# A six-stage mixture-of-experts network: the choice kept in row order, slots found by pairs of experts, gathers seven experts ahead, and one set of semaphores for each kind of stage

### What is the reference?

```python
x = x + 0.5 * L0_ffn(ln(x))      # 32 experts, 8 chosen for each token
x = x + L0_attn(ln(x))           # gated, in chunks of 32
x = x + 0.5 * L0_ffn(ln(x))
x = x + 0.5 * L1_ffn(ln(x))      # 8 experts, 1 chosen
x = x + L1_attn(ln(x))           # retention
x = x + 0.5 * L1_ffn(ln(x))

# L0_ffn: E, K, H, I, SI = 32, 8, 128, 64, 256; CAP = 256
scores = sigmoid(x @ router_weight.T)
_, idx = top_k(scores + bias, K)
w = scores[idx] / (sum + 1e-20) * 2.5
pos = number of earlier rows that chose the same expert      # kept if pos < CAP
buf[expert * CAP + pos] = x[token]
g, u = split(buf @ gate_up_proj)
ye = (silu(min(g, 7)) * clip(u, -7, 7)) @ down_proj
routed = segment_sum(ye * w, token)
shared = (silu(x @ shared_gate.T) * (x @ shared_up.T)) @ shared_down.T
```

### Which lines change?

In the routed stages:

- The choice is written by VectorE as `picked`, in row order (tile, expert). ScalarE copies it into `chosen` (expert, tile), and GpSimd takes its shifted copy from `picked`.
- The copy of the counts, the copy of `before` and the first `reach` move up between the operations on the last piece's weights.
- Slots are looked up for two experts at a time (16 pairs) where it was four (8 sets). Four pairs come early, as two sets did; four more come behind each of the steps 0, 1 and 2, where two sets came ahead of each.
- GpSimd gathers seven experts before the first addition, and then one expert seven ahead, where it was six and six.

In all stages: the semaphores of a kind of stage are allocated once and raised to one in the prologue, ahead of use; SyncE clears and raises them again within a stage between two of the same kind. No stage raises its own ahead of a barrier or clears them at its end with another; one clear and one barrier stand at the end of the program.

```diff
-    def block(self):
-        nc = self.m.nc
-        engines = (nc.sync, nc.scalar, nc.vector, nc.tensor, nc.gpsimd)
-        for n, handle in enumerate(self.handles):
-            engines[n % len(engines)].sem_inc(handle, ONE)
-        nc.all_engine_barrier()
-        return nc.Block()
...
 def stage(m, name, kind):
     with ExitStack() as ctx:
-        s = Stage(m, name, ctx)
-        yield s
-        m.nc.clear_and_free_semaphores(s.handles + s.from_zero)
-        m.nc.all_engine_barrier()
+        yield Stage(m, name, kind, ctx)
...
+    def set_again(self, engine):
+        for handle in self.handles:
+            engine.sem_clear(handle)
+        self.set_to_one(engine)
...
+        PAIRS_EARLY = 4
+        PAIRS_BESIDE = {n: range(PAIRS_EARLY * (n + 1), PAIRS_EARLY * (n + 2)) for n in range(3)}
...
# vector, routing
-                    nc.vector.tensor_tensor(picked, rest[:], biased[:], ALU.is_lt).then_inc(chosen_ready, 1)
+                    nc.vector.tensor_tensor(picked[:, at, :], rest[:], biased[:], ALU.is_lt).then_inc(picked_ready, 1)
...
                     chained(nc.vector.tensor_reduce(total[:], rest[:], AX, ALU.add))
+                    if n == PIECES - 1:
+                        dve.wait_ge(counts_summed, ONE + 1)
+                        nc.vector.tensor_scalar(tile_count[:], count_bank, 1.0, None, ALU.mult).then_inc(count_ready, 1)
                     chained(nc.vector.tensor_scalar(total[:], total[:], 1e-20, None, ALU.add))
                     chained(nc.vector.reciprocal(inverse[:], total[:]))
+                    if n == PIECES - 1:
+                        dve.wait_ge(before_summed, ONE + 1)
+                        nc.vector.tensor_scalar(before[:], before_bank, 1.0, None, ALU.mult).then_inc(before_ready, 1)
+                        dve.wait_ge(before_ready, ONE + 1)
+                        reach(0)
                     nc.vector.scalar_tensor_tensor(weights[:, at, :], ...).then_inc(weights_ready, 1)
...
# vector and tensor, steps
                     if n + 1 < STEPS0:
                         activated(n + 1)
+                    for q in PAIRS_BESIDE.get(n, ()):
+                        look_up(q)
...
                 for n in range(STEPS0):
-                    for g in SETS_BESIDE.get(n, ()):
-                        look_up(g)
                     step(n)
...
# scalar
+                def spread_choice(n):
+                    act.wait_ge(picked_ready, ONE + n + 1)
+                    nc.scalar.activation(chosen[:, :, piece(n)], picked[:, piece(n), :].rearrange("p t e -> p e t"),
+                                         ACT.Copy).then_inc(chosen_ready, 1)
...
# gpsimd
+                for expert in range(LEAD):
+                    gather(expert)
+                for expert in range(E0):
+                    step = expert // 2
+                    if expert + LEAD < E0:
+                        gather(expert + LEAD)
+                    if not expert:
+                        pool.wait_ge(sum_cleared, ONE + 32)
+                    pool.wait_ge(y_ready, ONE + step + 1)
```

More of the change, by code:

```diff
@@ L98 @@
 CONSTANTS, SPANS = constant_table()
+SIGNALS = {
+    "routed_moe": (
+        "ln_stats_ready ln_step ln_root_ready small_loaded expert_loaded tails_set sum_cleared xn_ready "
+        "xt_summed xt_ready logits_summed scores_ready route picked_ready chosen_ready chosen_shifted "
+        "weights_ready rows_stored counts_summed count_ready before_summed before_ready ranks_summed "
+        "ranks_ready reached_ready found_summed late_ready index_summed spare_ready slots gt_summed "
+        "gt_ready gu_summed min_ready clip_ready weight_ready act_ready h_ready ht_summed ht_ready "
+        "y_summed y_ready y_free shared_in_summed gate_ready hidden_ready shared_summed x_updated "
+        "reloaded0 reloaded1 reloaded2 reloaded3 reloaded_odd0 reloaded_odd1 reloaded_odd2 reloaded_odd3",
+        "even_added odd_added gathered0 gathered1 gathered2 gathered3"),
+    "gated_attention": (
+        "ln_stats_ready ln_step ln_root_ready loaded xn_ready xt_summed xt_ready proj_summed squared "
+        "gate_summed z_ready mid_vector mid_scalar cumulated totalled proj_copied0 proj_copied1 "
+        "proj_copied2 proj_copied3 ss_ready0 ss_ready1 qkv_ready decayed_ready left_taken qkt_summed "
+        "qkt_ready heads_ready gates_ready decay_summed decay_ready scores_summed probs_ready state_step "
+        "pv_ready carried cross_ready o_summed o_ready o_gated o_squared o_ss_ready o_rooted o_scale "
+        "on_ready ot_summed ot_ready out_summed x_updated",
+        ""),
+    "top1_moe": (
+        "ln_stats_ready ln_step ln_root_ready small_loaded experts_loaded numbered cleared emb_scaled "
+        "xn_ready xt_summed xt_ready logits_summed logits_ready route counted xst_summed xst_ready "
+        "number_ready current_ready up_summed act_ready y_summed y_ready y_free x_updated out_stored "
+        "xs_loaded0 xs_loaded1 xs_loaded2 xs_loaded3 back_loaded0 back_loaded1 back_loaded2 back_loaded3",
+        "scattered returned0 returned1 returned2 returned3"),
+    "retention": (
+        "ln_stats_ready ln_step ln_root_ready loaded xn_ready xt_summed xt_ready q_summed k_summed "
+        "v_summed q_ready k_ready v_ready scores_summed probs_ready out_summed x_updated",
+        ""),
+}
 class Machine:
@@ L121, in __init__ @@
         self.zeros = self.sbuf("zeros", [P, 10 * P], F32)
+        self.signals = {kind: Signals(self, kind) for kind in ("routed_moe", "gated_attention", "retention")}
+        self.signals["top1_moe"] = Signals(self, "top1_moe", self.signals["gated_attention"].handles)
     def sbuf(self, name, shape, dtype, ctx=None):
@@ L128, in c, with __init__, next_stage, set_to_one @@
         return self.const[:, a:b]
+class Signals:
+    def __init__(self, m, kind, shared=()):
+        names, self.from_zero = (text.split() for text in SIGNALS[kind])
+        self.m, self.kind = m, kind
+        self.handles = [shared[n] if n < len(shared) else m.nc.alloc_semaphore(f"{kind}_{name}")
+                        for n, name in enumerate(names)]
+        self.at = dict(zip(names, self.handles))
+        self.indirect = []
+    def next_stage(self):
+        new = [self.m.nc.alloc_semaphore(f"{self.kind}_{name}{len(self.indirect)}") for name in self.from_zero]
+        self.indirect += new
+        self.at.update(zip(self.from_zero, new))
+    def set_to_one(self, engine):
+        for handle in self.handles:
+            engine.sem_inc(handle, ONE)
+    def set_again(self, engine):
+        for handle in self.handles:
+            engine.sem_clear(handle)
+        self.set_to_one(engine)
 class Stage:
-    def __init__(self, m, name, ctx):
-        self.m, self.name, self.ctx, self.handles, self.from_zero = m, name, ctx, [], []
+    def __init__(self, m, name, kind, ctx):
+        self.m, self.name, self.kind, self.ctx = m, name, kind, ctx
+        m.signals[kind].next_stage()
     def sbuf(self, name, shape, dtype=F32):
@@ L140, in sems, with stage @@
     def sems(self, names):
[L141 to L149, removed]
-    def block(self):
-        nc = self.m.nc
-        engines = (nc.sync, nc.scalar, nc.vector, nc.tensor, nc.gpsimd)
-        for n, handle in enumerate(self.handles):
-            engines[n % len(engines)].sem_inc(handle, ONE)
-        nc.all_engine_barrier()
-        return nc.Block()
+        return [self.m.signals[self.kind].at[n] for n in names.split()]
 @contextmanager
-def stage(m, name):
+def stage(m, name, kind):
     with ExitStack() as ctx:
-        s = Stage(m, name, ctx)
-        yield s
-        m.nc.clear_and_free_semaphores(s.handles + s.from_zero)
-        m.nc.all_engine_barrier()
+        yield Stage(m, name, kind, ctx)
 def next_statistics(m, group):
@@ L247, in prologue @@
     nc = m.nc
[L248 to L278, removed]
@@ L281, in routed_moe, with _ @@
-def routed_moe(m, name):
+    const_loaded, derived, *loaded = (nc.alloc_semaphore(f"prologue_{n}") for n in
+                                      ["const_loaded", "derived"] + [f"x_loaded{n}" for n in range(PIECES)])
+    with nc.Block() as block:
+        @block.sync
+        def _(sp):
+            x_dram = m.dram["x"].rearrange("(n p) h -> p n h", p=P)
+            for n in range(PIECES):
+                at = slice(PIECE * n, PIECE * n + PIECE)
+                sp.dma_start(m.x[:, at, :], x_dram[:, at, :]).then_inc(loaded[n], 16)
+                if not n:
+                    sp.dma_start(m.const[:], m.dram["const"]).then_inc(const_loaded, 16)
+            m.signals["retention"].set_to_one(sp)
+        @block.scalar
+        def _(act):
+            m.signals["gated_attention"].set_to_one(act)
+        @block.gpsimd
+        def _(pool):
+            m.signals["routed_moe"].set_to_one(pool)
+        @block.vector
+        def _(dve):
+            nc.vector.memset(m.zeros[:], 0.0).then_inc(derived, 1)
+            nc.vector.memset(m.ones_bf[:], 1.0).then_inc(derived, 1)
```

(155 more changed lines are left out.)

37 lines of the change are left out of this document (14 added, 23 removed).

### What does the profiler show before the change?

How to read it: one execution, slowest core, us unless ns; L and a number is a source line. 1 busy time by engine, 2 the same in 40 slices (tenths; PEclk the granted TensorE clock), 3 DMA queues, 4 the chain that set the end, 5 groups by cost and what they waited for, 6 DMA issues and landing times. The chain is left out here.

```text
span 1284.7 us, 24031 instructions
## 1 busy us (share of the span) xinstructions
PE 775.8 (60%) x8372; PEld 623.5 (49%) x8372; DVE 577.3 (45%) x1723; ACT 347.2 (27%) x891; POOL 592.1 (46%) x580
## 2 busy tenths in 40 slices
PE   2456755607779998463676564050699286605893
PEld 2435645504446666362465453050678265605882
DVE  6733322255546665785432221750244456502443
ACT  1111211105823333330121111010455142103552
POOL 0268888830056665004688888107344101073342
PEclk9999977757889999755588777555799788557997
DMA  7843333370000000087233333771111201811115
GB/s 221 204 100 47 46 46 46 42 147 11 1 3 0 0 0 2 0 218 187 39 47 46 47 46 44 204 154 53 52 56 53 80 7 43 188 51 51 57 55 147
DMA packets 126824, 91.28 MB, mean 71 GB/s; under 512 B 18736, under 2 KB 119344, under 8 KB 126128
## 3 DMA queue, kind: packets, MB, share of 16 engines
q1 hardware_dynamic: 97584, 62.21, 19.1%
q0 software_dynamic: 29184, 28.37, 12.6%
HBM read 50.82 MB, written 39.72 MB: 70 GB/s over the span
## 5 line engine op out<-in xcount | busy, mean ns | idle before, releaser
L759 POOL DMA_INDIRECT sum<-s_y,s_index x128 | 204.6, 1599 | 51.0 <-issue 35.1
L736 POOL DMA_INDIRECT s_got<-dispatch,s_index x128 | 127.7, 997 | 51.1 <-issue 37.2
L1403 POOL DMA_INDIRECT token_out<-s_y,s_number x80 | 77.3, 967 | 129.1 <-DVE s_y L1495 129.1
L1596 PE MATMUL banks<-s_xs_t,s_current 128*128 128x128 f32 x640 | 96.1, 297 | 18.0 <-ACT s_xs_t L1524 17.6
L1395 POOL DMA_INDIRECT sorted_in<-s_tokens,s_slot x64 | 62.8, 981 | 85.6 <-DVE s_ended L1465 66.7
L1479 DVE TENSOR_SCALAR s_current<-s_experts 128x1157 f32 x80 | 65.4, 818 | 75.7 <-PE banks L1596 35.1
L1596 PEld LDWEIGHTS banks<-s_xs_t,s_current 128*128 128x128 f32 x640 | 82.2, 201 | 32.7 <-ACT s_xs_t L1524 29.7
L1531 ACT ACTIVATE s_h_t<-banks,s_current 128x128 f32<-128x128 f32 x320 | 90.6, 371 | 4.7 <-PE banks L1596 4.7
L498 DVE TENSOR_TENSOR s_y<-banks,s_weight 128x512 f32<-128x512 f32 x32 | 22.1, 692 | 151.2 <-POOLq L756 131.4
L1609 PE MATMUL banks<-s_current,s_h_t 128*128 128x128 f32 x640 | 84.8, 275 | 2.2 <-DVE s_y L1495 2.2
L1590 PE MATMUL banks<-const,s_xs 128*128 128x128 f32 x80 | 23.3, 291 | 100.6 <-DMA s_xs<-sorted_in 100.1
(11 more groups left out here) (243 smaller groups left out, 1792.1 us busy)
## 6 DMA issues: line engine op xcount, KB each, us to landing
s_experts<-in_L_ffn_experts SPq DMA_DIRECT2D x2, 4116.0 KB, 14.1
sum<-zeros SPq DMA_DIRECT2D x4, 2048.0 KB, 14.0
sorted_in<-s_empty SPq DMA_DIRECT2D x2, 2580.0 KB, 27.7
s_xs<-sorted_in SPq DMA_DIRECT2D x80, 64.5 KB, 1.8
s_gate_up<-in_L_ffn_gate_up SPq DMA_DIRECT2D x2, 2048.0 KB, 9.9
dispatch<-s_xn SPq DMA_DIRECT2D x8, 512.0 KB, 9.4
s_down<-in_L_ffn_down SPq DMA_DIRECT2D x4, 1024.0 KB, 11.5
s_xn<-sum SPq DMA_DIRECT2D x8, 512.0 KB, 6.3
```

The source lines that it names most:

```text
L736: pool.indirect_dma_start(got[:, u, HALVES * expert + k, :], None, dispatch, bass.IndirectOffsetOnAxis(ap=index[:, n:n + 1], axis=0)).then ...
L759: pool.indirect_dma_start(sums[expert], bass.IndirectOffsetOnAxis(ap=index[:, c:c + 1], axis=0), y[:, step % 2, HALVES * expert + k, :], N ...
L1403: pool.indirect_dma_start(dram["token_out"], bass.IndirectOffsetOnAxis(ap=number[:, n:n + 1], axis=0), y[:, n % RING, :], None).then_inc(r ...
L1596: last = nc.tensor.matmul(up_banks[u % RING][:, P * c:P * c + P], current[:, u % RING, P * c:P * c + P], xs_t[:, u % RING, :], start=True, ...
```

### What were the times without the change?

| | |
|---|---|
| time, median of 3 runs | 1286.08 us (1284.67 to 1287.05) |
| profiled execution | 1286.49 us |
| its span | 1284.7 us |
| PE busy | 775.8 us (60%) |
| DVE busy | 577.3 us (45%) |
| ACT busy | 347.2 us (27%) |
| POOL busy | 592.1 us (46%) |

### Did it help?

The kernel now needs 2.6% less time.

| | before | after |
|---|---|---|
| time, median of 4 runs each | 1286.54 us | 1251.54 us (1250.85 to 1252.52) |
| ratio, 95% interval | | 0.9737 (0.9723 to 0.975) |
| profiled execution, its span | 1286.49, 1284.7 us | 1251.1, 1249.3 us |
| busy: PE, DVE, ACT, POOL | 775.8, 577.3, 347.2, 592.1 us | 779.4, 574.7, 351.2, 591.8 us |

The engines are as busy as before; what went is idle time.

A forecast was written before the change was run, and what follows sets the result against it. GpSimd was taken to set the pace in routed stages. Per stage 4 + 6.5 - 3 = 7.5 us, 15 us for two, plus 8 us for barriers: 23 us less, 1263 us, range 1252 to 1275.

The forecast's parts named there:

- That GpSimd sets the pace in the routed stages: Routed stages, once gathers begin: GpSimd runs gathers and additions with 0.3 us of issue between, its one long gap 6.47 us.
- Stage boundaries: Between stages: without raising, clearing and one or two barriers, 1.5 us off each of five boundaries; 8 us in all.
- First gather 4 us sooner: Start of each routed stage: row-order choice saves about 3.5 us, ScalarE's copy returns 0.6, a pair's index comes 1 us sooner.
- The wait for the first y: GpSimd's 6.47 us gap per routed stage closes: two more gathers fill 2.5 us, y skips about 5.4 us of look-ups.
- 3 us given back in each stage for late slots: Ninth expert's slots, behind step 0 and next h: 5.3 us chain plus 2 us look-up against 3.8 us of additions.
- The rival, starvation at the steps 0 to 2 and a first gather held by the store: Routed stages: late slots cost 5 us or more a step, weights' store still delays first gather; about 1293 us; slower: 0.03.

### Why was the prediction right in direction and 12 us short?

The main cause of the outcome has two halves. The waits between the stages: with the new handling of the semaphores alone the kernel took 1272.3 us, 13.6 us less than before. And GpSimd's idle time in the two routed stages, 21 us: the first gather starts 5.4 us sooner in each, and the stretch from it to the last addition is 6.1 and 4.1 us shorter. The time, 1251.5 us, lies 12 us under the forecast of 1263 us and half a us outside its range.

- **That GpSimd sets the pace in the routed stages: held.** Its busy time did not change (592.1 and 591.8 us). From the first gather to the last addition it stood idle for 5.6 and 4.3 us less, and that stretch is 6.1 and 4.1 us shorter.
- **Stage boundaries, 8 us forecast, 13.6 us measured: the step that failed most.** The forecast took 1.5 us off each of five boundaries, a little at the prologue, and set a larger clear at the end against it. VectorE's wait fell by 2.2 us on average at the five (from 1.7 to 3.0 us to 0.3 us) and by 2.4 us behind the prologue, and the clear at the end grew from 0.24 to 0.85 us. The larger part were the raises, and TensorE set their length: in the trace of the kernel before it raises a semaphore every 0.151 us and VectorE every 0.093 us, and the barrier behind waits for the slower. Over six boundaries the raises took 7.0 us, the clears with their drains 2.3 us, and the barriers that went 4.0 us. One barrier put back alone added 0.33 us to VectorE's wait, which agrees; the raises put back alone, with no barrier behind them, added 4.8 us, which is VectorE's own share.
- **First gather 4 us sooner, 5.4 us measured.** The mechanism was right and the size low. The choice in row order took 0.42 us as estimated, for 1.27 us, and the product behind it 0.42 us for 0.59 us, which the forecast left out. ScalarE's copy put back about 0.2 us and not 0.6 us. With the choice back in expert order the first gather came 3.8 us later and the kernel took 1257.5 us, 5.9 us more. The other 1.5 us are the shorter way from a look-up's start to its index, 1.52 us for a pair and 2.72 us for a set, and 0.4 us for the copies moved up; that split is read from timelines, and the two were not run apart.
- **The wait for the first y: closed, as forecast, and mostly by the place of the look-ups.** The forecast gave 2.5 us of it to two more gathers and about 5.4 us to the look-ups. With six experts ahead in place of seven, GpSimd waited 1.9 and 2.9 us for y, so the two gathers fill 1.6 and 2.5 us; but the later wait for slots went away, and the kernel took 1252.5 us, about 1.5 us more by the trace. With the look-ups put ahead of the steps again, and seven experts ahead, it took 1257.1 us, and GpSimd waited 4.7 and 5.8 us for y.
- **3 us given back in each stage for late slots: the wait came, and was smaller.** It was 0.86 and 1.81 us with 0.3 us of issue in each, so 0.6 and 1.5 us, once, behind the first additions. The forecast set 5.3 and 2 us, for the next h and its look-up, against 3.8 us of additions. From the end of the first y to the index of the ninth expert it took 5.8 us in both stages, and the last early gathers and the additions covered 5.2 and 4.3 us of that. Pairs do look up more slowly than sets (6.0 us for four pairs, 5.4 us for two sets).
- **The rival, starvation at the steps 0 to 2 and a first gather held by the store: did not come.** Behind the steps 1 and 2 GpSimd waits for no slots, and the first gather still starts 0.9 us behind its index.

Summed, the terms forecast were 8 for the boundaries, 8 for the first gathers and 7 for the wait, and the trace has 13.3, 10.8 and 10.2 us. Each of the three was too low, so the time left the range though no single one was far off.

### What carries over to other kernels?

Read an engine's wait at a stage boundary beside the number of semaphores that the next stage raises: where it grows with that number, as here from 1.7 us (17) to 3.0 us (55), the housekeeping is the larger cost and not the barrier, and it can be done ahead by an engine that is idle. Look for the engine that finishes it last: here it was TensorE, and the wait on VectorE did not say so. Where one engine issues a queue of work without gaps, ask only what it waits for first: here work that nobody needed yet stood ahead of its first result, and moving it behind was worth 5.6 us, while the seventh expert ahead was worth about 1.5 us by the traces, and the time moved by 0.9 us, which is not clear of the noise. A transposed write on the engine that sets the pace is worth handing to an idle one: it cost VectorE 0.85 us a piece, and ScalarE made the turned copy in 0.64 us beside it.

### What was not expected of the hardware?

- A barrier of all five engines cost 0.33 us when the last engine arrived. The Trainium skill, Runtime: NRT & Kernel Launch, section The ~15µs preamble/postamble breakdown, gives about 355 ns for a pass over the five engines on the sync-barrier semaphore; it is another barrier, but the size agrees.
- A semaphore raise that stands as an instruction of its own cost 0.09 to 0.1 us on VectorE: 11 of them took 1.03 us. In the trace of the kernel before they follow each other every 0.093 us on VectorE, and every 0.151 us on TensorE.
- A 128x256 bf16 result written with the expert as the far step of each element (64 bytes) took 1.27 us, and 0.42 us in row order. The Trainium skill, Vector Engine (DVE) Microarchitecture Reference, section Measured stream behaviour on trn2, has a port stream at its full rate only where consecutive elements come in runs of neighbours, and gives 2.5 ns a column for single 32-bit words a small step apart against 1.05 ns. This trace agrees in direction and is larger: 4.96 ns an element against 1.64 ns, the fixed time of the instruction in both. ScalarE wrote the same turned copy in 0.64 us.
- The time from the first gather to the first step's rows is not fixed, and its cause is open. In the second routed stage it is 10.7 us after (566.28 to 577.00) and was 9.8 us before (592.15 to 601.99); in the first one it went the other way, 9.9 us after and 10.3 us before. The stores of zeros to the tables of sums start 2.3 us ahead of the first gather after and 4.7 us before, in both stages alike, so they do not explain it by their place alone. Nor does the earlier start: with the choice back in expert order, and the first gather 3.8 us later, it was 10.8 us in the second stage.
